# Two weight loads moved from SyncE's DMA queue to ScalarE's in a fused macaron block

### What is the reference?

```python
def ffn(x, W_r, W_k, W_v, mu_r, mu_k):
    x_prev = concatenate([zeros(B, 1, C), x[:, :-1, :]], axis=1)
    xr = mu_r * x + (1.0 - mu_r) * x_prev
    xk = mu_k * x + (1.0 - mu_k) * x_prev
    return sigmoid(xr @ W_r.T) * (square(relu(xk @ W_k.T)) @ W_v.T)

def attn(x):                       # heads of 64, phi(u) = elu(u) + 1
    q, k, v = phi(x @ W_Q.T), phi(x @ W_K.T), x @ W_V.T
    # for each token: S = gamma*S + k (x) v;  z = gamma*z + k
    # out = (S.q) / (z.q + 1e-6), gamma = sigmoid(decay_log)
    return (out * sigmoid(x @ W_g.T + b)) @ W_O.T

x = x + 0.5 * ffn(layernorm(x))
x = x + attn(layernorm(x))
x = x + 0.5 * ffn(layernorm(x))
```

### What does the change do?

The loads of fr and fv are taken out of SyncE's list and are issued by ScalarE, behind the constants and ahead of its first activation. On SyncE the second x tile then follows fk directly, and everything behind it moves up.

```diff
             sp.dma_start(X[:, 0, :], x_d[0, :, 0, :]).then_inc(s_x0[0], 16)
             load_w("fk")
-            load_w("fr")
             load_x(1)
-            load_w("fv")
             load_x(2)
             for n in ("k", "q", "v"):
                 load_w(n)
@@
             act.dma_start(X[:, 1, :], x_d[0, :, 1, :]).then_inc(s_x0[1], 16)
             act.dma_start(small[:, :], small_d).then_inc(s_small, 16)
+            for n in ("fr", "fv"):
+                act.dma_start(staged(n), w_d[n]).then_inc(s_w[n], 16)
```

### What did one profiled run look like?

How to read it: one execution, slowest core, us unless ns; L and a number is a source line. 1 busy time by engine, 2 the same in 40 slices (tenths; PEclk the granted TensorE clock), 3 DMA queues, 4 the chain that set the end, 5 groups by cost and what they waited for, 6 DMA issues and landing times. The chain is left out here.

```text
span 142.5 us, 4397 instructions; the slowest of 8 cores (140.1 to 142.5 us)
## 1 busy us (share of the span) xinstructions
PE 133.2 (93%) x1650; PEld 124.5 (87%) x1650; DVE 117.3 (82%) x259; ACT 90.9 (64%) x181; POOL 56.5 (40%) x89
## 2 busy tenths in 40 slices
PE   7798896999999999999999999999999969999990
PEld 7797795999979998898989898999999869999990
DVE  2486897779978999968999887699996799869892
ACT  3169999999994566056755117080799325999940
POOL 4145077882030239704505001086723374363222
PEclk9999999999999999999999999999999999999999
DMA  4999900000036000332740362103152100000224
GB/s 139 177 314 278 344 9 2 0 0 5 0 74 141 11 0 7 74 77 42 163 97 0 78 147 44 37 5 74 23 129 62 21 5 0 0 0 0 81 74 147
DMA packets 10677, 10.25 MB, mean 72 GB/s; under 512 B 1312, under 2 KB 9248, under 8 KB 10656
## 3 DMA queue, kind: packets, MB, share of 16 engines
q1 hardware_dynamic: 10368, 9.84, 26.6%
q10 hardware_dynamic: 288, 0.14, 0.3%
HBM read 4.47 MB, written 1.05 MB: 39 GB/s over the span
## 5 line engine op out<-in xcount | busy, mean ns | idle before, releaser
L680 ACT ACTIVATE yh<-yg 128x512 fp32r<-128x512 f32 (+1 forms) x9 | 5.2, 583 | 17.1 <-DVE yg L921 16.1
L451 POOL TENSOR_TENSOR yl<-yg,yh 128x512 fp32r<-128x512 f32 (+1 forms) x6 | 6.8, 1130 | 17.0 <-ACT yh L680 14.1
L741 DVE BATCH_NORM_STATS2 bn<-X 128x6 f32<-128x256 f32 x24 | 9.1, 415 | 1.9 <-DMA X<-x 1.7
L861 DVE TENSOR_TENSOR at<-ps_qk,dmask 128x512 f32<-128x512 f32 x16 | 10.2, 677 | 0.0
L978 PE MATMUL ps_num<-blank 128*128 128x128 f32 x54 | 8.8, 334 | 1.1 <-DVE blank L695 1.1
L490 POOL TENSOR_TENSOR rs<-ve,m_half 128x2 f32<-128x2 f32 x12 | 8.3, 694 | 3.4 <-DVE ve L751 2.7
L978 PEld LDWEIGHTS ps_num<-blank 128*128 128x128 f32 x54 | 8.5, 247 | 1.1 <-DVE blank L695 1.1
L419 POOL TENSOR_TENSOR ksl<-ksq,ksh 128x512 fp32r<-128x512 f32 (+1 forms) x4 | 4.6, 1154 | 12.2 <-ACT ksh L619 9.8
L1116 PE MATMUL ps_num<-vv,at 128*64 128x65 f32 x256 | 9.2, 224 | 0.0
L488 POOL TENSOR_TENSOR ve<-mv,ln_eps 128x2 f32<-128x2 f32 x10 | 3.1, 314 | 15.0 <-DVE mv L747 14.9
L849 DVE STREAM_TRANSPOSE raw_<-phi_k 128x512 f32<-128x512 f32 x8 | 8.9, 1108 | 0.0
(11 more groups left out here) (151 smaller groups left out, 441.0 us busy)
## 6 DMA issues: line engine op xcount, KB each, us to landing
kt<-raw_ SPq DMA_DIRECT2D x16, 128.0 KB, 2.7
yt<-raw_ SPq DMA_DIRECT2D x24, 64.0 KB, 2.2
out<-X SPq DMA_DIRECT2D x8, 128.0 KB, 1.8
X<-x SPq DMA_DIRECT2D x3, 256.0 KB, 6.8
xn_f<-xn_f SPq DMA_DIRECT2D x12, 64.0 KB, 2.1
phi_k<-w_k SPq DMA_DIRECT2D x1, 512.0 KB, 8.9
phi_q<-w_q SPq DMA_DIRECT2D x1, 512.0 KB, 9.8
qd<-w_v SPq DMA_DIRECT2D x1, 512.0 KB, 10.5
```

The source lines that it names most:

```text
L451: eng.tensor_tensor(in_blocks(yl[c % 2], half), yg[:, :, cols_of(half)].rearrange("p n (d t) -> p n d t", t=ROWS), in_blocks(yh[c % 2], ha ...
L680: act.activation(in_blocks(yh[c % 2], half), yg[:, :, cols_of(half)].rearrange("p n (d t) -> p n d t", t=ROWS), ACT.Copy).then_inc(s_yh, w ...
L741: last = dve.bn_stats(bn[:, at_, z, :], X[:, Z * g + z, :])
L861: last = dve.tensor_tensor(at[:, :, e, :], ps_qk[e][:, :, :], dmask[:, :, e, :], ALU.mult)
```

### What were the times without the change?

| what | value |
|---|---|
| time, median of 3 runs | 143.74 us |
| lowest run | 143.51 us |
| the profiled execution's own time | 144.36 us |
| its span, slowest core | 142.5 us |
| spans of the 8 cores | 140.1 to 142.5 us |
| PE busy | 133.2 us, 93% |
| DVE busy | 117.3 us, 82% |
| ACT busy | 90.9 us, 64% |
| POOL busy | 56.5 us, 40% |
| ScalarE issues: x half / constants | at 0.74 / 1.18 us |
| SyncE issues: x half / fk / fr / x tile 1 / fv / x tile 2 / k | at 0.74 / 1.18 / 1.65 / 2.12 / 2.59 / 3.07 / 3.54 us |
| time of one such issue | 0.38 to 0.46 us |

### Faster or slower?

Slower: a run takes 0.58% more time than it did.

The changed kernel takes 144.19 us (median of 22 runs) against 143.38 us of the kernel before in the same comparison: ratio 1.0058, 95% interval 1.0039 to 1.0076. That is 0.8 us more. The time lies inside the forecast range and within the 2% band, but the sum of the forecast was zero. One of the 22 runs (148.35 us) was in a slower state of the chip, with one core at a lower granted clock, and the ratio leaves such runs out.

What follows compares the result with a forecast made beforehand. The bound was a chain without the moved transfers: the constants' landing, waited for 3.00 us, then the first block from 5.96. Its terms summed to zero, some tenths either way, giving 143.8 us, range 142.7 to 145.0.

Steps and rivals of the forecast that it cites:

- the sum of the forecast: On the path that bounds the kernel, the change was to add zero, with some tenths either way from the constants' landing.
- the constants would land as before: At the start, the first use of the constants waits 3.00 us and starts at 5.96; their landing varies by some tenths.
- the whole first block starts from them: VectorE handles the decay constants before the first normalisation, so normalise, transpose, mix and first product start from the constants' landing.
- the second x tile frees nothing: VectorE reads it at 9.41 without a transfer wait; its statistics follow the mixing, so landing earlier gains nothing.
- ScalarE's two further issues cost nothing: ScalarE issues for about 0.9 us more (2 x 0.43), inside the 3.00 us that it idles.
- fr would land near 8.3 through sharing: If the two queues share the engines, fr and the second x tile finish together, fr near 8.3 instead of 7.15.
- the slack: fr may land up to about 8.9 without harm, because the copy behind its rounding waits 0.51 us on VectorE.
- fv would end with the third x tile near 9.9: With shared engines fv ends near 9.9, still ahead of ScalarE's rounding of it at 11.05.
- The way to a slower end: fr after 9, or constants 1.5 us later, slides the first block to 145.2 us; slower by over 2% had chance 0.03.
- The term for the moved loads: Moving two 256 KB transfers behind the constants in ScalarE's queue adds no bytes and zero time on the path.
- the forecast's allowance of some tenths: Some tenths of a microsecond either way on the path, from the landing of the constants.

### Why the range held and the sum did not

The change made the kernel 0.8 us slower (143.38 to 144.19 us, ratio 1.0058) because fr and fv land later, on the mean of the cores at 8.39 and 10.70 us instead of 6.85 and 8.86, and ScalarE, which works through its list in order, waits for them: 0.3 to 1.2 us for fr on five cores, 0.9 and 1.5 us for fv on two.

What the waits cost is seen in one stretch of ScalarE's list, from its first share of the previous token, which needs neither weight, to the rounding of q behind the first block. Before, it took 9.03 to 9.12 us on every core. Now it takes 9.05 and 9.03 us on the two cores without a wait and 9.24 to 11.40 us on the six with one; the mean is 9.77 instead of 9.05 us. With the weights loaded as before and two transfers of 80 bytes issued by ScalarE beside them it was 9.04 us. With the use of fr and fv moved back, so that nothing waits for them, it was 9.57 us under the old order of loads and 9.56 us under the new, and the times differ by 0.18 us (143.98 and 144.16).

That the longer stretch is the 0.8 us is inferred from these runs; with the use moved back, the scatter of the times leaves room for a loss of up to about 0.6 us by another way. The granted clock of TensorE is not that way: it fell to 0.50 for some 3 us on the core with the longest wait, but a core's mean clock is under 0.99 in only five of the 21 runs that the ratio counts, and without these five their mean is 144.18 instead of 144.23 us.

Point by point:

- That the constants would land as before was right: 5.30 us on the mean against 5.24. That the whole first block starts from them held on half of the cores. There, before, the first share followed the first use of the constants by 1.8 us; on the other four it took 1.9 to 2.8 us, so something else ended last.
- That the second x tile frees nothing was right: its statistics follow the mixing on VectorE, with no wait before or after. It did not even come earlier, landing near 8.0 us in both kernels.
- That ScalarE's two further issues cost nothing was right as far as the runs resolve it. With the weights loaded as before and two transfers of 80 bytes issued by ScalarE beside them the ratio was 1.0011 (0.998 to 1.0043).
- That fr would land near 8.3 through sharing was right on the mean (8.39; 7.86 to 9.46 over the cores). The step behind it failed: the slack, by which fr could land until about 8.9 without harm.
    - It was read on the one core of the page. That core's constants were the latest of the eight, at 5.98 us, so its first block was late and its ScalarE reached fr at 8.47. On the other cores the constants landed from 4.38 to 5.88 and ScalarE reached fr from 7.69 us on.
    - It counted only the 0.51 us that the copy behind fr's rounding waits for VectorE anyway. GpSimd takes the low part of fr ahead of its work for the normalisation of group 1, and before the change that work was done only some 0.1 to 0.2 us ahead of ScalarE. On the four cores that now wait for fr alone, by 0.3, 0.5, 0.8 and 1.2 us, the stretch is longer by 0.2, 0.4, 0.7 and 1.1 us: nearly the whole wait.
- That fv would end with the third x tile near 9.9 failed too. It landed at 10.70 on the mean, at 12.15 on the worst core. The forecast shared the engines evenly between fv and an x tile of equal size; but on that core SyncE's queue had gone on to the 512 KB weights, and from 8 to 10 us moved 0.44 MB to ScalarE's 0.13. When SyncE held those weights back, fv landed at 9.92 and no core waited for it.
- The way to a slower end that the forecast named, the shared queue bringing fr too late, is what happened, at a smaller size than its 145.2 us. Its condition was fr later than 9 us; only one core met that (9.46), and it has one of the two longest spans. Waits for fr cost time well before 9, and the late fv was not among its ways.
- The range of 142.7 to 145.0 us held by its width. The term for the moved loads was put at zero and came out at 0.8 us, and the forecast's allowance of some tenths was for the constants, which did not move. That 144.19 lies only 0.4 us above the forecast of 143.8 is in part luck: the kernel before, taken at 143.74, measured 143.38 beside it.

The Trainium skill says in DMA: Bandwidth & Descriptors, section "Issuing engines are not separate DMA queues", that transfers started by different engines run on the same 16 DMA engines and interleave, and that starting them from several engines saves only the sequencer's time. The trace agrees: the bytes are the same, both weights land over 1.5 us later, and the time that SyncE's issues saved ended no wait. The same page, section "Queues, rings and completion order", has each engine take turns between its queues a packet at a time, a packet there being typically some 9 to 17 descriptors. The profile's packets are single pieces of some 2 to 4 KB, so their counts do not test that rule: on core 0 they were 118 and 97 for the two queues from 5.6 to 7 us, and 80 against 145 from 8 to 10 us. What made the second sharing uneven no run here shows.

A part done alone did not cost a part of the loss. With fr alone on ScalarE's queue the ratio was 1.0058, with waits for fr of 0.3 to 2.3 us on seven cores; with fv alone it was 1.0063, though nothing waited for fv: fr and the second x tile, which had stayed on SyncE's queue, were late instead, fr by 0.2 to 0.8 us and the x tile by 0.4 to 1.2 us, on five cores each. In that run the constants also came late on two cores, and how much of the loss is theirs is open. In one queue the transfers landed here in the order of their use (fr 6.85, second x tile 8.0, fv 8.86 us). In two, what was needed first gave up engine time to what was needed later.

### What carries over to other kernels?

While the DMA engines were busy, a second queue was no second path here: it replaced the order in which the transfers landed by a sharing, and delayed what was first. Before a load is moved, read on every core when it lands and when its users are ready, and take the smallest distance; the slowest core, whose page one reads, was here the one that came to its weight last.

An in-order engine that waits for a weight passes the wait on to everything behind it. The slack of its next instruction is not the whole answer: every engine that takes the result in order has a slack of its own, and here GpSimd's was the smaller, 0.1 to 0.2 us against 0.51. Placing the use of a weight later takes the wait away but need not pay: in the kernel before it cost 0.24% (ratio 1.0024, 1.0002 to 1.0046), and with the changed loads the ratio was 1.0044 (1.0014 to 1.0073) against 1.0058 without it, which the runs do not separate.

### What did the runs show of the hardware?

The landing of the constants, 10 KB issued at the same time on every core, took from 3.2 to 4.8 us in one execution of the kernel before. The two cores where it took longest, 4.7 and 4.8 us, were the two with the longest spans there, 142.1 and 142.5 us against 140.1 to 141.1 on the others.

A transfer of 256 KB is over only with its last packets. On core 0 of the changed kernel ScalarE's queue moved nothing from 10 to 11 us and three packets after that, and all of fv counted as landed only at 12.15.

TensorE's granted clock fell after one of two like waits. On one core of the changed kernel it idled 2.24 us and then ran at 0.50, the 1.2 GHz level, from 14.25 to 17.5 us, so that four products took 1.20 us that had taken 0.71; on another it idled 1.57 us and stayed at 1.00, the 2.4 GHz level.
